# 32-column tiles for every TensorE product, the weighted sum spread over the pairs, and no loop on TensorE

### Which function is being tuned?

```python
def _L0_gnn_ref(X, A, W, b):                      # x: (64,128,128), adj: (64,128,128)
    A_hat = A + jnp.eye(N)
    d = (jnp.sum(A_hat, axis=-1) + 1e-6) ** (-0.5)
    support = jnp.einsum('bnm,bmf->bnf', d[:, :, None] * A_hat * d[:, None, :], X)
    return jax.nn.relu(jnp.einsum('bnf,of->bno', support, W) + b)

def _L1_gnn_ref(x, adj, W1, b1, W2, b2, gamma, beta):
    hi = jnp.einsum('bsh,hk->bsk', x, W1[:H])
    hj = jnp.einsum('bsh,hk->bsk', x, W1[H:])
    h = jax.nn.relu(hi[:, :, None, :] + hj[:, None, :, :] + b1)
    y = jnp.einsum('bijk,kl->bijl', h, W2) + b2
    y = _layernorm(y, gamma, beta)
    return jnp.einsum('bij,bijh->bih', adj, y)

x = _layernorm(x + _L0_gnn_ref(x, adj, W, b))
x = _layernorm(x + _L1_gnn_ref(x, adj, W1, b1, W2, b2, gamma, beta))
```

### Which lines change?

Every product is issued as four products of 32 columns of the stationary operand, each writing 32 partitions of the same PSUM region. The transpose of `x1s` becomes such a product with the identity. The two visits of the weighted sum become 16 blocks of 8 products, one per pair, placed behind the products of later pairs; the assignment of nodes to groups and column groups changes with it, and ScalarE waits pair by pair for the sum before it overwrites `a`. Three VectorE steps for the epilogue stand one pair later. TensorE's program has its 64 batches written out one after the other, while the other engines keep their loop.

```diff
--- before.py
+++ after.py
@@ -36,10 +36,12 @@
 
     PE_SUPPORT = 3
     PE_LINEAR = 5
-    PE_HALF1 = 7
     PE_TRANSPOSE = 9
     PE_PROJECT = 10
-    PE_HALF0 = 14
+
+    SUM_HERE = {14: (0,), 15: (1,)}
+    SUM_BACK = {0: (2,), 1: (3,), 2: (4,), 3: (5,), 4: (6,), 5: (7,), 7: (8, 9), 8: (10, 11), 9: (12,), 10: (13,), 11: (14, 15)}
+    PE_ADD_B2 = 11
...
-        wn = sb("wn", [N, COLG, GROUPS // COLG, UNITS])
+        wn = sb("wn", [N, COLG, PAIRS, 2])
...
         def node(g, e):
-            return 32 * (g % COLG) + UNITS * (g // COLG) + e
+
+            return 32 * (2 * (g % 2) + e // 2) + 2 * (g // 2) + e % 2
...
             def weights(s, half, at):
                 k = half_no(s, half)
-                C = HALF // COLG
-                n0 = half * C * UNITS
-                adj_v = adjt[:, ds(at, 1), :].rearrange("p o (q r) -> p (o q) r", q=COLG)[:, :, n0:n0 + C * UNITS]
-                gp.tensor_tensor(nw[:, 3, :].rearrange("p (c q e) -> p q c e", q=COLG, e=UNITS), adj_v.rearrange("p q (c e) -> p q c e", e=UNITS),
-                                 y0[:, :].rearrange("p (c q e) -> p q c e", q=COLG, e=UNITS), ALU.mult).then_inc(nw_w, 1)
+                adj_v = adjt[:, ds(at, 1), :].rearrange("p o (q r) -> p (o q) r", q=COLG)[:, :, 2 * half * HALFP:2 * (half + 1) * HALFP]
+                gp.tensor_tensor(nw[:, 3, :].rearrange("p (c q r) -> p q c r", q=COLG, r=2), adj_v.rearrange("p q (c r) -> p q c r", r=2),
+                                 y0[:, :].rearrange("p (c q r) -> p q c r", q=COLG, r=2), ALU.mult).then_inc(nw_w, 1)
...
-                    if p == 12 and not first:
+                    if p == 13 and not first:
                         level(s - 1)
...
-                    if p == 12 and not first:
+                    if p == 13 and not first:
                         scale_gamma(s - 1)
...
-                        if p == 11 and part == 1 and not first:
+                        if p == 12 and part == 1 and not first:
                             sum_row(s - 1)
...
             def move_a(s, p, base):
-                if p % HALFP == 0:
-
-                    after_earlier(ac, contracted, half_no(s - 1, p // HALFP))
+
+                after_earlier(ac, contracted, base + (p + 1 - PAIRS))
                 ac.wait_ge(a_made, base + (p + 1))
...
+
+            def tiled(to, stationary, moving, start, stop):
+                for c in range(0, 128, 32):
+                    last = pe.matmul(to[c:c + 32, :], stationary[:, c:c + 32], moving, start=start, stop=stop)
+                return last
+
             def products(s, p, base):
                 pe.wait_ge(h_dve, base + (p + 1))
                 pe.wait_ge(h_act, base + (p + 1))
                 after_earlier(pe, a_moved, base + (p + 1 - ring_reuse(p)))
                 for half in range(2):
                     for e in range(UNITS):
-                        last = pe.matmul(ring[:, 2 * TURN[p] + half, HID * e:HID * (e + 1)], h[:, p % HRING, half * UNITS + e, :], w2m[:, :],
-                                         start=True, stop=True)
+                        for c in range(0, 128, 32):
+                            last = pe.matmul(ring[c:c + 32, 2 * TURN[p] + half, HID * e:HID * (e + 1)], h[:, p % HRING, half * UNITS + e, c:c + 32], w2m[:, :],
+                                             start=True, stop=True)
                 last.then_inc(a_made, 1)
 
-            def contract_half(s, half):
-                if half == 0:
+            def contract(s, p):
+                if p == 0:
 
                     after_earlier(pe, ep_gamma, s - 1)
-                pe.wait_ge(w_ready, half_no(s, half))
-                pe.wait_ge(a_moved, (s - 1) * PAIRS + (half + 1) * HALFP)
-                for step in range(half * HSTEPS, (half + 1) * HSTEPS):
-                    for e in range(UNITS):
-                        for q in range(COLG):
-
-                            g = COLG * step + q
-                            at = ZP + ZW * (UNITS * g + e) - (UNITS * step + e)
-                            last = pe.matmul(contr[32 * q:32 * q + 32, 0:HID], z[:, at:at + ZW],
-                                             a[:, g, :].rearrange("p (b w e) -> p b e w", b=2, e=2)[:, e // 2, e % 2, :],
-                                             start=(step == 0 and e == 0), stop=False)
+                if p % HALFP == 0:
+                    pe.wait_ge(w_ready, half_no(s, p // HALFP))
+                    pe.wait_ge(a_moved, (s - 1) * PAIRS + (p + HALFP))
+                for r in range(2):
+                    for q in range(COLG):
+
+                        at = ZP + ZW * (2 * UNITS * p + 2 * q + r) - (2 * p + r)
+                        last = pe.matmul(contr[32 * q:32 * q + 32, 0:HID], z[:, at:at + ZW],
+                                         a[:, 2 * p + q // 2, :].rearrange("p (b w e) -> p b e w", b=2, e=2)[:, q % 2, r, :],
+                                         start=(p == 0 and r == 0), stop=False)
                 last.then_inc(contracted, 1)
 
             def add_b2(s):
 
                 pe.wait_ge(wn_ready, half_no(s, 1))
                 pe.wait_ge(b2s, 2)
-                pe.matmul(contr[:, 0:HID], wn[:, :, :, :].rearrange("p q c e -> p (q c e)"), b2c[:, :], start=False, stop=True).then_inc(summed, 1)
+                tiled(contr[:, 0:HID], wn[:, :, :, :].rearrange("p q c r -> p (q c r)"), b2c[:, :], False, True).then_inc(summed, 1)
 
...
-                pe.matmul(misc[:, 0, :], xs[:, :], ahat_t[:, :], start=True, stop=True).then_inc(supp_made, 1)
+                tiled(misc[:, 0, :], xs[:, :], ahat_t[:, :], True, True).then_inc(supp_made, 1)
 
             def linear(s):
                 pe.wait_ge(supp_moved, s)
-                pe.matmul(misc[:, 1, :], supp_t[:, :], w0t[:, :], start=True, stop=True).then_inc(lin_made, 1)
+                tiled(misc[:, 1, :], supp_t[:, :], w0t[:, :], True, True).then_inc(lin_made, 1)
 
             def transpose_x1(s):
                 pe.wait_ge(x1_ready, s)
-                pe.transpose(misc[:, 2, :], x1s[:, :], ident[:, :]).then_inc(x1t_made, 1)
+                tiled(misc[:, 2, :], x1s[:, :], ident[:, :], True, True).then_inc(x1t_made, 1)
 
             def project(s):
                 pe.wait_ge(x1t_moved, s)
-                pe.matmul(misc[:, 3, :], w1a[:, :], x1t[:, :], start=True, stop=True)
-                pe.matmul(misc[:, 0, :], w1b[:, :], x1t[:, :], start=True, stop=True).then_inc(uv_made, 1)
+                tiled(misc[:, 3, :], w1a[:, :], x1t[:, :], True, True)
+                tiled(misc[:, 0, :], w1b[:, :], x1t[:, :], True, True).then_inc(uv_made, 1)
 
             def iteration(s, first, last):
                 base = (s - 1) * PAIRS if isinstance(s, int) else pe.snap((s - 1) * PAIRS)
@@ -723,15 +730,17 @@
                         support(s + 1)
                     if p == PE_LINEAR and not last:
                         linear(s + 1)
-                    if p == PE_HALF1 and not first:
-                        contract_half(s - 1, 1)
-                        add_b2(s - 1)
                     if p == PE_TRANSPOSE and not last:
                         transpose_x1(s + 1)
                     if p == PE_PROJECT and not last:
                         project(s + 1)
-                    if p == PE_HALF0:
-                        contract_half(s, 0)
+                    if not first:
+                        for back in SUM_BACK.get(p, ()):
+                            contract(s - 1, back)
+                        if p == PE_ADD_B2:
+                            add_b2(s - 1)
+                    for here in SUM_HERE.get(p, ()):
+                        contract(s, here)
 
             pe.wait_ge(filled, N_FILLED)
             pe.wait_ge(consts_l0, N_CONST_L0)
@@ -740,11 +749,10 @@
             transpose_x1(1)
             project(1)
             pe.wait_ge(w2s, 6)
-            iteration(1, True, False)
-            with pe.Fori(2, BATCH) as s:
-                iteration(s, False, False)
-            iteration(BATCH, False, True)
-            contract_half(BATCH, 1)
+            for s in range(1, BATCH + 1):
+                iteration(s, s == 1, s == BATCH)
+            for p in range(2, PAIRS):
+                contract(BATCH, p)
             add_b2(BATCH)
```

More of the change, by code:

```diff
@@ L123, in gnn_two_layer_kernel @@
         a_stat = sem("a_stat")
+        contracted = sem("contracted")
         sq_ready = sem("sq_ready")
@@ L136, in gnn_two_layer_kernel @@
         wn_ready = sem("wn_ready")
-        contracted = sem("contracted")
         loaded = sem("loaded")
@@ L307, in weights_by_node @@
             def weights_by_node(s, half):
-                C = HALF // COLG
                 if half == 0:
                     after_earlier(gp, summed, s - 1)
-                gp.tensor_tensor(wn[:, :, half * C:(half + 1) * C, :], nw[:, 3, :].rearrange("p (c q e) -> p q c e", q=COLG, e=UNITS),
-                                 nw[:, 2, :].rearrange("p (c q e) -> p q c e", q=COLG, e=UNITS), ALU.mult).then_inc(wn_ready, 1)
```

(2 more changed lines are left out.)

### Where does the old version spend its time?

One profiled execution on the slowest core, in us unless ns is written; L12 is line 12 of the kernel. 1 busy time (PEld: TensorE's weight loads), 2 busy tenths in 40 slices (PEclk: granted clock), 3 DMA queues, 4 the chain that ended last, 5 costly groups with the idle time before them and its releaser, 6 DMA issues.

```text
span 2467.0 us, 93157 instructions
## 1 busy us (share of the span) xinstructions
PE 2436.7 (99%) x33472; PEld 2391.4 (97%) x33472; DVE 2363.9 (96%) x8910; ACT 2323.6 (94%) x5761; POOL 789.7 (32%) x2058
## 2 busy tenths in 40 slices
PE   7999999999999999999999999999999999999997
PEld 6999999999999999999999999999999999999997
DVE  7999999999999999999999999999999999999996
ACT  7999999999999999999999999999999999999996
POOL 2233333332333333323333333233333332333332
PEclk9999999999999999999999999999999999999999
DMA  0000000000000000000000000000000000000000
GB/s 24 6 9 4 9 9 4 9 7 6 9 4 9 9 4 9 8 5 9 4 9 9 4 9 8 5 9 4 9 9 4 9 8 5 9 4 9 9 1 5
DMA packets 38467, 17.64 MB, mean 7 GB/s; under 512 B 4528, under 2 KB 38448, under 8 KB 38448
## 3 DMA queue, kind: packets, MB, share of 16 engines
q1 hardware_dynamic: 37584, 17.06, 2.4%
q10 hardware_dynamic: 864, 0.33, 0.1%
HBM read 13.18 MB, written 4.19 MB: 7 GB/s over the span
## 4 chain that ended last, share of the span: by engine, by line
PE 98%; ACT 1%; issue 0%; DVE 0%; POOL 0%; DMA 0%; SPq 0%; POOLq 0%; DVEq 0%
PE ring L670 74%; PE contr L686 20%; PE contr L695 1%; PE misc L715 1%; PE misc L716 1%; PE misc L707 1%; PE misc L703 1%; ACT a L568 0%; ACT h L559 0%; PE misc L711 0%; DMA betar<-in_beta 0%; SPq L233 0%; DVE h L397 0%; DVE st L405 0%; POOL l0rs L269 0%
## 5 line engine op out<-in xcount | busy, mean ns | idle before, releaser
L670 PE MATMUL ring<-w2m,h 128*128 128x128 f32 x16384 | 1897.8, 276 | 2.4 <-DVE h L397 2.4
L670 PEld LDWEIGHTS ring<-w2m,h 128*128 128x128 f32 x16384 | 1862.5, 192 | 16.0 <-issue 15.8
L405 DVE BATCH_NORM_STATS2 st<-a 128x6 f32<-128x256 f32 x4096 | 1436.1, 410 | 75.2 <-ACT a L568 63.6
L559 ACT ACTIVATE h<-uv 128x128 f32<-128x128 f32 x4096 | 1313.2, 411 | 0.1
L568 ACT ACTIVATE a<-ring 128x1024 f32<-128x1024 f32 x1024 | 1141.4, 1115 | 111.1 <-PE ring L670 111.1
L397 DVE TENSOR_SCALAR h<-uv 128x128 f32<-128x128 f32 x4096 | 953.6, 289 | 2.7 <-ACT uv L576 2.7
L686 PE MATMUL contr<-a,z 128*32 128x128 f32 x16384 | 501.7, 278 | 6.7 <-POOL z L305 6.7
L686 PEld LDWEIGHTS contr<-a,z 128*32 128x32 f32 x16384 | 465.1, 108 | 23.1 <-POOL z L305 6.9
L289 POOL TENSOR_TENSOR nw<-y,var 128x64 f32<-128x64 f32 x128 | 46.0, 360 | 824.1 <-ACT y L594 824.1
L278 POOL TENSOR_SCALAR sq<-st,b2len,sums 128x64 f32<-128x64 f32 x128 | 92.2, 721 | 244.7 <-DVE st L405 244.7
L328 POOL TENSOR_SCALAR eprs<-epmv 128x1 f32<-128x1 f32 x64 | 18.8, 294 | 246.4 <-DVE epmv L451 246.4
(11 more groups left out here) (63 smaller groups left out, 847.8 us busy)
## 6 DMA issues: line engine op xcount, KB each, us to landing
nodes<-in_x SPq DMA_DIRECT2D x64, 64.0 KB, 1.7
adjn<-in_adj SPq DMA_DIRECT2D x64, 64.0 KB, 1.9
adjt<-in_adj_t SPq DMA_DIRECT2D x64, 64.0 KB, 1.8
out<-adjn SPq DMA_DIRECT2D x64, 64.0 KB, 1.6
ident<-in_ident ACTq DMA_DIRECT2D x1, 64.0 KB, 2.1
w0t<-in_w_t ACTq DMA_DIRECT2D x1, 64.0 KB, 2.3
b0r<-in_b ACTq DMA_DIRECT2D x1, 64.0 KB, 2.9
w2raw<-in_w SPq DMA_DIRECT2D x1, 64.0 KB, 2.8
```

The source lines that it names most:

```text
L405: last = ve.bn_stats(st[:, n0:n0 + 2, :].rearrange("p e c -> p (e c)"), a[:, g, 2 * b * HID:2 * b * HID + 2 * HID])
L559: last = ac.activation(h[:, p % HRING, half * UNITS + e, :], uv[:, late, 1, :], ACT.Relu, bias=uv[:, late, 0, i:i + 1])
L670: last = pe.matmul(ring[:, 2 * TURN[p] + half, HID * e:HID * (e + 1)], h[:, p % HRING, half * UNITS + e, :], w2m[:, :], start=True, stop=True)
```

### How long did it take before?

| | |
|---|---|
| median of 3 executions | 2469.41 us (2468.25 to 2469.57) |
| the profiled execution | 2469.01 us, span 2467.0 us |
| granted TensorE clock | 0.998 |
| TensorE (PE) busy | 2436.7 us, 99%, 33472 matmul records |
| weight loads (PEld) busy | 2391.4 us, 97%, 33472 |
| VectorE (DVE) busy | 2363.9 us, 96% |
| ScalarE (ACT) busy | 2323.6 us, 94% |
| GpSimd (POOL) busy | 789.7 us, 32% |
| chain that ended last | PE 98% (`ring` L670 74%, `contr` L686 20%) |

### What was predicted before the run?

The prediction took TensorE to bound the kernel: 2469 us, less 5 us for the tiles, plus 24 us for unhidden semaphore waits, gives 2488 us, with 8 chances in 10 for 2425 to 2545 us.

### Faster or slower?

Slower: a run takes 2.8% more time than it did.

The changed kernel took 2536.36 us (2532.15 to 2543.5, four executions) against 2469.49 us: a ratio of 1.0275, with a 95% interval of 1.0247 to 1.0302. It is slower by 67 us. The forecast was 2488 us, slower by 19.

What follows compares the result with a forecast made beforehand.

Steps and rivals of the forecast that it cites:

- the likeliest case: Whole kernel: 2488 us, a bit slower than 2469 us; slower by over 0.2% was given 0.62.
- TensorE's 1328 records a batch: TensorE's stream after the change: 1024 product, 256 sum and 48 other records at 28.5 ns, 37.85 us against 37.93 us.
- 5 us off: Gain on TensorE from the tiles alone over 64 batches, about -5 us.
- 24 us for semaphore waits: Waits ahead of each pair's products, unhidden by narrow records: 29 to 44 us in all, half to two thirds counted.
- The price of a tiled product: Products on TensorE: 28.5 ns per 32-column record, taken from the sum; four cost 114.0 ns against 111.7 ns full-width.
- its faster case: Tiled products stream at 27 ns or less, waits hidden; VectorE sets the end, about 2420 us; faster by over 0.2%: 0.30.
- The turn of the loop: TensorE's loop over batches: its turn, about 0.1 us a batch, counted as a gain already in the 37.85 us.
- The gaps at changes of width: TensorE going from narrow to full-width work: 15.8 and 13.5 us of issue wait in all, gains within the 37.85 us.

### Why was the prediction wrong?

The prediction said slower, and it was, inside the stated range; but the likeliest case gave 19 us for a loss of 67, and for the wrong reason. It priced TensorE's 1328 records a batch, took 5 us off for them, added 24 us for semaphore waits, and put the bringing of TensorE's instructions at nothing. That last step is the one that failed. The measured loss is the difference of two larger terms, and the prediction missed both, so that it had the direction right is luck.

**The main cause: TensorE waits for its own instructions.** Four narrow records stand where one full-width record stood, so a batch has about 2,680 TensorE instructions instead of about 1,070, and they are fetched in blocks of 256 while the program runs: 669 packets of 16 KB, where the kernel before had 12. A block is used up in about 3.54 us when narrow records run without a gap. From the start of one packet to the start of the next it takes 3.62 us on average behind the quick packets (under 1.0 us) and 3.97 us behind the slow ones (over 1.3 us). So the weight loads stop at block borders: 451 times for over 150 ns in 2300 us, mostly 126 to 128 loads apart, and a batch takes 39.15 us on average against 37.93 us. The gaps between matmuls of over 250 ns sum to 2.2 us of it beyond the normal distance, about 140 us over 64 batches. What shows it as the cause is a run on the changed kernel with three of its 16 pairs made full-width again, which takes 144 of the 1328 records of a batch away: those stops of the loads fell from 204.2 to 22.5 us, and the time from 2536.36 to 2451.38 us, which is 0.7% below the kernel before. And with products in two tiles of 64 columns, where packets come 6.24 us apart, no gap was left at any block border.

**The price of a tiled product was set too high.** The prediction took the 28.5 ns of a 32-column record of the weighted sum for every narrow record, and so found the tiles worth only 5 us. Narrow product records follow each other at 27.2 to 27.3 ns, 109 ns for four against 111.7 ns for a full-width one; the sum kept its 28.5 ns. 1024 x 27.3 + 256 x 28.5 + 48 x 27.3 ns is 36.6 us a batch, against 37.93 us. Without its gaps the mean batch of the changed kernel is 39.15 - 2.2 = 37.0 us, so the tiles bring about 0.9 us a batch, some 60 us in all. No run tells what fills the 0.4 us between 36.6 and 37.0. The prediction had named the strided operands as a possible reason for the 28.5 ns, and put it into its faster case; that the products are cheaper is shown, that the operands are why is not.

**The 24 us for unhidden semaphore waits were not seen.** The prediction held that narrow records come probably as fast as they can be issued, so that nothing hides the waits ahead of each pair. With six of 16 pairs in tiles and the program written out, 128 narrow records took 3.49 us, 27.3 ns each with the waits of the pairs included, and the kernel took 2468.97 us, as the kernel before. By the sum above, the waits in the changed kernel can cost at most the 0.4 us a batch that is left. What a fast stream of records exposed was the supply of instructions.

**The turn of the loop, counted as 0.1 us a batch, was worth nothing.** The kernel before with only its TensorE program written out took 2470.03 us, a ratio of 1.0003 (0.9993 to 1.0013). The gaps at changes of width, which the sum had as a gain, are real: in the kernel with products in tiles of 64 columns and all else in 32, with 26 changes a batch, each cost about 0.15 us and the kernel took 2613.41 us.

**The account.** About 140 us of late instruction blocks less about 60 us of cheaper records and fewer changes of width is 80 us a run, near the 70.8 us between the two profiled spans (2537.8 and 2467.0). What the prediction never asked was how many instructions TensorE has to be given per microsecond. The page of before could not show it, as its loop of about 1,070 instructions was kept; the diff could: the batches written out, and 2.5 times the instructions in each.

Left open is why a block comes no earlier. In the changed kernel's trace a packet starts about 1.2 us after the loads have resumed, and never less than 2.28 us after the one before has landed, as if each were asked for only when the one before is entered; its own 0.9 to 1.4 us then decide whether there is a gap. That the distance to the next packet grows with a packet's own time (3.62, 3.72, 3.85 and 3.97 us on average for packets of under 1.0, 1.0 to 1.15, 1.15 to 1.3 and over 1.3 us) bears this out; in the kernel before with its program written out, which needs a block every 9.1 us, it does not grow. All this is read from times that lie side by side; no run changed it.

### What carries over to other kernels?

Count TensorE's instructions, not only its columns: at 27.3 ns for a load and a matmul a block of 256 is used up in 3.5 us, and in the changed kernel the next one took 3.6 to 4.0 us. Wide work between the tiles gave the blocks time to catch up: here three full-width pairs in 16 turned a loss of 67 us into a gain of 17. And before a loop's body is made longer, look whether it is still kept: with about 1,070 instructions it was, with about 1,700 it was not, and the loop then cost 388 us.

### What did the hardware show that was not expected?

- A loop of TensorE was free or very dear. The body of about 1,070 instructions left 12 instruction packets in the whole trace. The body of about 1,700 left 568, and its turn cost 6.4 us a batch (44.4 against 37.94 us written out): 3.9 us of idle time on TensorE, and a granted clock of 0.50 for some 7 us around the second of two stops.
- Four products on four column groups were slightly cheaper than one on the full width: 109 against 111.7 ns. Two of 64 columns also take 109 ns: 32 records last 1.97 us in the timeline, (1.97 - 0.28) / 31 = 54.5 ns each.
- Every change of width between 64 and 32 columns stopped the loads for about 0.2 us (0.31 us from load to load) and cost TensorE about 0.15 us.
- ScalarE's 128x1024 move out of PSUM took 1175 ns in the tiled kernel against 1115 ns before. With three wide pairs it is 1171 ns, with six tiled pairs and the batches written out 1128 ns, and with products in tiles of 64 columns 1129 ns; why it grows was not tried.
